# Experts' second product with tokens in the partitions, and expert work dealt out by single products between the counts of a search

**Profiler page.** How to read it: one execution, slowest core, us unless ns; L and a number is a source line. 1 busy time by engine, 2 the same in 40 slices (tenths; PEclk the granted TensorE clock), 3 DMA queues, 4 the chain that set the end, 5 groups by cost and what they waited for, 6 DMA issues and landing times.

```text
span 395.8 us, 7980 instructions; the slowest of 8 cores (393.4 to 395.8 us)
## 1 busy us (share of the span) xinstructions
PE 367.2 (93%) x2847; PEld 248.5 (63%) x2847; DVE 300.3 (76%) x833; ACT 250.7 (63%) x438; POOL 179.7 (45%) x228
## 2 busy tenths in 40 slices
PE   4699999799989989999999999999999889999993
PEld 2467777588878745666666666666665546554551
DVE  3689999998896367697777887777876885687782
ACT  2578767644333567877767876777767674554454
POOL 1276655523320827386786858857474102000003
PEclk9999999999999989999999999999999999999999
DMA  7992000000000000000000000000000000000000
GB/s 167 273 322 87 0 2 1 2 0 2 0 2 0 0 2 2 2 2 0 2 2 2 2 2 0 2 2 2 2 2 0 2 2 2 1 0 1 2 0 26
DMA packets 3750, 9.14 MB, mean 23 GB/s; under 512 B 352, under 2 KB 2144, under 8 KB 3456
## 3 DMA queue, kind: packets, MB, share of 16 engines
q1 hardware_dynamic: 3712, 8.64, 7.5%
HBM read 8.37 MB, written 0.26 MB: 22 GB/s over the span
## 4 chain that ended last, share of the span: by engine, by line
PE 66%; DVE 22%; issue 5%; POOL 2%; ACT 2%; DMA 1%; DVEq 0%; POOLq 0%; SPq 0%; ACTq 0%
PE ps L1445 12%; PE ps L1415 9%; PE ps L1510 9%; PE ps L1566 5%; PE ps L1274 5%; PE ps L1555 4%; DVE probs L1068 4%; PE ps L1275 4%; DVE probs L1075 4%; PE ps L1437 3%; DVE search_halves L1218 2%; DVE fh L985 2%; DVE stats L339 2%; PE ps L1536 2%; PE ps L408 2%
## 5 line engine op out<-in xcount | busy, mean ns | idle before, releaser
L1068 DVE SCALAR_TENSOR_TENSOR probs<-ps,cst 128x1024 f32<-128x1024 f32 x64 | 77.9, 1217 | 31.1 <-PE ps L1445 31.1
L561 POOL TENSOR_TENSOR dense<-dense,cst 128x512 f32<-128x512 f32 x48 | 61.0, 1274 | 61.6 <-ACT dense L832 61.5
L762 ACT ACTIVATE probs<-probs 128x1024 f32<-128x1024 f32 x64 | 67.6, 1056 | 22.6 <-DVE probs L1068 22.6
L1445 PE MATMUL ps<-dense 32*128 32x256 f32 (+1 forms) x512 | 64.7, 525 | 1.5 <-DVE probs L1068 1.1
L1510 PE MATMUL ps<-probs,vx 128*32 128x256 f32 (+1 forms) x1024 | 52.2, 331 | 1.9 <-ACT oT L846 0.9
L1445 PEld LDWEIGHTS ps<-dense 32*128 32x128 f32 x512 | 36.9, 186 | 24.4 <-PE ps L1445 11.0
L1415 PE MATMUL ps<-ax,wqkv 128*128 128x256 f32 x192 | 50.9, 391 | 0.7 <-ACT ax L728 0.7
L1510 PEld LDWEIGHTS ps<-probs,vx 128*32 128x32 f32 x1024 | 27.2, 109 | 27.1 <-issue 6.3
L770 ACT ACTIVATE he<-ps,vec 128x512 f32<-128x512 f32 x32 | 21.9, 687 | 29.3 <-PE ps L1555 29.2
L1075 DVE SCALAR_TENSOR_TENSOR probs<-ps,cst 128x1024 f32<-128x1024 f32 x32 | 38.8, 1214 | 0.1
L1415 PEld LDWEIGHTS ps<-ax,wqkv 128*128 128x128 f32 x192 | 33.4, 192 | 6.7 <-issue 3.0
(11 more groups left out here) (179 smaller groups left out, 734.3 us busy)
## 6 DMA issues: line engine op xcount, KB each, us to landing
w1s<-w_dram SPq DMA_DIRECT2D x1, 2048.0 KB, 13.3
w2s<-w_dram SPq DMA_DIRECT2D x1, 2048.0 KB, 19.0
fh<-ints_dram SPq DMA_DIRECT2D x1, 576.0 KB, 14.5
x<-x_in SPq DMA_DIRECT2D x2, 256.0 KB, 5.1
wts<-weights_in_dram SPq DMA_DIRECT2D x1, 452.0 KB, 5.7
cst<-consts_dram SPq DMA_DIRECT2D x1, 385.5 KB, 5.9
cst<-consts_dram SPq DMA_DIRECT2D x1, 320.0 KB, 6.6
out_dram<-yout SPq DMA_DIRECT2D x1, 256.0 KB, 2.4
```

The source lines that it names most:

```text
L561: pool.tensor_tensor(slots(r), slots(r), cst[:, at:at + T].unsqueeze(1).broadcast_to([P, HALVES, T]), ALU.mult).then_inc(a_qk, 1)
L762: act.activation(p, p, ACT.Exp, scale=SCALE).then_inc(a_pd, 1)
L1068: dve.scalar_tensor_tensor(first_keys(k, pair).rearrange("p (h c) t -> p h (c t)", c=2), ps[:, 2 + 2 * pair:4 + 2 * pair, :].rearrange("p ...
L1445: return pe.matmul(out.rearrange("p (i t) -> p i t", i=2), dense[rows, ring, KEY + j, keys], dense[rows, ring, qs:qs + 2, queries], start= ...
```

**Starting point.**

| what | value |
|---|---|
| median of 3 runs | 397.3 us (396.26 to 397.54) |
| profiled execution: its time | 397.7 us |
| its slowest core's span | 395.8 us (all cores 393.4 to 395.8) |
| TensorE busy | 367.2 us, 93% |
| VectorE busy | 300.3 us, 76% |
| ScalarE busy | 250.7 us, 63% |
| GpSimd busy | 179.7 us, 45% |
| granted clock, by core | 0.990 to 0.998 |

**Reference program.**

```python
B, L, D = (4, 128, 128); E, H = (8, 512); CAPACITY = 6
logits = jnp.einsum('bld,ed->ble', x, gate_weight)
expert_k = B * L * CAPACITY
kth_val = jnp.sort(logits.reshape(-1))[expert_k - 1]
mask = (logits >= kth_val).astype(x.dtype)
gates = logits * mask
h = jax.nn.gelu(jnp.einsum('bld,ehd->bleh', x, w1) + b1, approximate=True)
y = jnp.einsum('bleh,edh->blde', h, w2) + b2.T[None, None]
out = jnp.einsum('blde,ble->bld', y, gates)
...
x = x + _L1_ffn_ref(_layernorm(x, axis=-1), ...)
```

**Modification.** The second product takes the hidden units of 128 tokens as its weights and the expert's weights as its moving operand, four products to a chunk, so that its result has the tokens in the partitions. The transposes of the expert outputs are gone. The bias no longer goes in with the evacuation: the gates are turned, and one product per block of gates and biases is added to the sums. Gated products of experts 0 to 5 come between the expert slots on ScalarE. The last expert is read out of PSUM. TensorE's share between two counts is given in single products (seven to a slot).

```diff
-EARLY = 5
-EARLY_SLOT = CHUNKS + 1
-SLOTS = CHUNKS + 5
+EARLY = 6
+KEPT = EXPERTS - 1
+TURN_SLOT = CHUNKS - 2
+WEIGH_SLOT = CHUNKS - 3
+SLOT_PRODUCTS = 3 + TB
+SLOTS = CHUNKS + 2
...
+        def expert_bank(e, j):
+            return 7 if (e, j) == (KEPT, TB - 1) else 4 + e % 2
+        def bias_bank(j):
+            return 1 if j == TB - 1 else 6
+        def expert_out(e, j):
+            return ye[:, e, j, :] if e < KEPT else ps[:, expert_bank(e, j), j * P:(j + 1) * P]
... ScalarE, in and after the expert slots
-                    act.activation(ye[:, e % 2, :], ps[:, 4 + e % 2, :], ACT.Identity, bias=vec[:, V_B2 + e:V_B2 + e + 1]).then_inc(m_y, 1)
-                if i >= 8 and (i - 8) % EC == 0:
-                    e = (i - 8) // EC
-                    act.wait_ge(m_turn, e + 1)
-                    act.activation(yT[:, e, :, :].rearrange("p n c -> p (n c)"), ps[:, (1, 6)[e % 2], :], ACT.Copy).then_inc(m_yT, 1)
+            def keep_expert(e):
+                if e < KEPT:
+                    act.wait_ge(m_w2, (e + 1) * EC)
+                    act.activation(ye[:, e, :, :].rearrange("p n c -> p (n c)"), ps[:, 4 + e % 2, :], ACT.Copy).then_inc(m_y, 1)
...
             for i in range(SLOTS):
-                if i == EARLY_SLOT:
+                if i == TURN_SLOT:
+                    act.wait_ge(m_turn, 1)
+                    act.activation(gates_T, ps[0:EXPERTS, 1, :], ACT.Copy).then_inc(m_gates, 1)
+                expert_slot(i)
+                if i == WEIGH_SLOT:
                     act.wait_ge(gates_ready, 1)
-                    gated_products(0, EARLY)
-                expert_slot(i)
+                if WEIGH_SLOT <= i < WEIGH_SLOT + EARLY // 2:
+                    gated_products(2 * (i - WEIGH_SLOT), 2 * (i - WEIGH_SLOT) + 2)
+            act.wait_ge(m_bias, 1)
+            act.activation(shares[:, EARLY, :], ps[:, bias_bank(TB - 1), (TB - 1) * P:TB * P], ACT.Copy).then_inc(m_weighed, 1)
             gated_products(EARLY, EXPERTS)
... VectorE, after the search
+            gated_sums(0, EARLY, 0)
+            dve.wait_ge(m_bias, 1)
+            dve.wait_ge(m_sum, EARLY * (TB - 1))
+            most = yout[:, 0:TB - 1, :].rearrange("p n c -> p (n c)")
+            dve.tensor_tensor(most, ps[:, bias_bank(0), 0:(TB - 1) * P], most, ALU.add).then_inc(m_sum, TB - 1)
+            gated_sums(EARLY, EXPERTS, EARLY + 1)
... TensorE
-            def second(c):
+            def second(c, b):
...
-                pe.matmul(ps[:, 4 + e % 2, :], w2s[:, c * P:(c + 1) * P], he[:, c % 4, :], start=(j == 0), stop=(j == EC - 1)).then_inc(m_w2, 1)
+                mm = pe.matmul(ps[:, expert_bank(e, b), b * P:(b + 1) * P], he[:, c % 4, b * P:(b + 1) * P], w2s[:, c * P:(c + 1) * P],
+                               start=(j == 0 and opens), stop=(j == EC - 1 and closes))
...
-            def turn_expert(e):
...
+            def turn_gates():
+                pe.wait_ge(gates_ready, 1)
+                for j in range(TB):
+                    mm = pe.transpose(ps[0:EXPERTS, 1, j * P:(j + 1) * P], gates[:, j * EXPERTS:(j + 1) * EXPERTS], ident)
+                mm.then_inc(m_turn, 1)
+            def gated_bias():
+                pe.wait_ge(m_gates, 1)
+                for j in range(TB):
+                    mm = pe.matmul(ps[:, bias_bank(j), j * P:(j + 1) * P], gates_T[:, j * P:(j + 1) * P], wts[0:EXPERTS, W_B2:W_B2 + P], start=True, stop=True)
+                mm.then_inc(m_bias, 1)
+            def products(lo, hi):
+                for u in range(lo, hi):
+                    i, p = u // SLOT_PRODUCTS, u % SLOT_PRODUCTS
+                    if p < 3 and i < CHUNKS:
+                        first(i, p)
+                    if p >= 3 and 2 <= i < CHUNKS + 2:
+                        second(i - 2, p - 3)
...
-                step = (1, 4)[i] if i < 2 else 2 + i % 2
-                half_slots(at, at + step)
+                step = 1 if i == 0 else 13 if i % ROUNDS == 1 else 9
+                products(at, at + step)
...
-            half_slots(at, 2 * SLOTS)
+            products(at, at + 10)
+            turn_gates()
+            products(at + 10, at + 21)
+            gated_bias()
+            products(at + 21, SLOT_PRODUCTS * SLOTS)
```

More of the change, by code:

```diff
@@ L52 @@
 SIGN = [1, -1, -1, 1, 1, 1, 1, 1]
-ARENA = 43776
+ARENA = 42500
 W_K, W_V, W_R, W_O0 = 0, 128, 256, 384
@@ L62 @@
 W_OT = W_KROPE + HALVES * P
-W_COLS = W_OT + P
+W_B2 = W_OT + P
+W_COLS = W_B2 + P
 WIDE = P + EXPERTS
@@ L67 @@
 V_B1 = V_GATE + EXPERTS
-V_B2 = V_B1 + CHUNKS
-V_COLS = V_B2 + EXPERTS
+V_COLS = V_B1 + CHUNKS
 L_DQ, L_UQ, L_DKV, L_UK, L_UV = 0, 128, 640, 768, 1024
@@ L233, in build @@
         he = cut("he", 4 * MT, ("p (a t) -> p a t", dict(a=4)))
-        ye = cut("ye", 2 * MT, ("p (a t) -> p a t", dict(a=2)))
+        gates_T = cut("gates_T", MT)[0:EXPERTS, :]
         search_halves = cut("search_halves", 1024)
@@ L240, in build @@
         used[0] = after_experts
-        shares = cut("shares", EXPERTS * P, ("p (e t) -> p e t", dict(e=EXPERTS)))
+        shares = cut("shares", (EXPERTS + 1) * P, ("p (e t) -> p e t", dict(e=EXPERTS + 1)))
         yout = cut("yout", MT, ("p (n c) -> p n c", dict(n=TB)))
-        yT = cut("yT", EXPERTS * MT, ("p (e n c) -> p e n c", dict(e=EXPERTS, n=TB)))
+        ye = cut("ye", KEPT * MT, ("p (e n c) -> p e n c", dict(e=KEPT, n=TB)))
         consts_in, ident_in, tables_in, weights_in, x_first_in, x_second_in, x_rest_in, latent_in = sem("consts_in"), sem("identity_in"), sem("tables_in"), sem("weights_in"), sem("x_first_in"), sem("x_second_in"), sem("x_rest_in"), sem("latent_in")
@@ L442, in build @@
         m_w1, m_gelu, m_w2 = sem("p4_w1_done"), sem("p4_gelu_ready"), sem("p4_w2_done")
-        m_y, m_turn, m_yT, m_sum, m_weighed, m_added, stored = sem("p4_expert_out_ready"), sem("p4_expert_out_turned"), sem("p4_expert_outT_ready"), sem("p4_gated_sums"), sem("p4_gated_products"), sem("p4_gated_products_added"), sem("p4_out_stored")
+        m_y, m_turn, m_gates, m_bias, m_sum, m_weighed, m_added, stored = sem("p4_expert_out_kept"), sem("p4_gates_turned"), sem("p4_turned_gates_ready"), sem("p4_gated_bias_done"), sem("p4_gated_sums"), sem("p4_gated_products"), sem("p4_gated_products_added"), sem("p4_out_stored")
+        def expert_bank(e, j):
[4 more added lines that the diff above has]
+            return ye[:, e, j, :] if e < KEPT else ps[:, expert_bank(e, j), j * P:(j + 1) * P]
         xv = x_in.rearrange("(n p) c -> p n c", p=P)
@@ L465, in _ @@
             sp.dma_start(w2s, w2_in).then_inc(w2_loaded, 16)
-            sp.wait_ge(m_sum, EXPERTS * (TB - 1))
-            sp.wait_ge(m_added, EXPERTS)
+            sp.wait_ge(m_sum, (EXPERTS + 1) * (TB - 1))
+            sp.wait_ge(m_added, EXPERTS + 1)
             sp.dma_start(outv, yout).then_inc(stored, 16)
@@ L630, in _ @@
             last_rstd(NT - 1)
[L631 to L635, removed]
+            for n in range(EXPERTS + 1):
+                pool.wait_ge(m_weighed, n + 1)
+                if n:
+                    pool.wait_ge(m_added, n)
+                pool.tensor_tensor(yout[:, TB - 1, :], shares[:, n, :], yout[:, TB - 1, :] if n else x[:, TB - 1, :], ALU.add).then_inc(m_added, 1)
         @block.scalar
@@ L771, in expert_slot @@
                 if i >= 6 and (i - 6) % EC == 0:
-                    e = (i - 6) // EC
+                    keep_expert((i - 6) // EC)
+            def keep_expert(e):
+                if e < KEPT:
                     act.wait_ge(m_w2, (e + 1) * EC)
-                    if e >= 2:
-                        act.wait_ge(m_turn, e - 1)
-                    act.activation(ye[:, e % 2, :], ps[:, 4 + e % 2, :], ACT.Identity, bias=vec[:, V_B2 + e:V_B2 + e + 1]).then_inc(m_y, 1)
-                if i >= 8 and (i - 8) % EC == 0:
-                    e = (i - 8) // EC
-                    act.wait_ge(m_turn, e + 1)
-                    act.activation(yT[:, e, :, :].rearrange("p n c -> p (n c)"), ps[:, (1, 6)[e % 2], :], ACT.Copy).then_inc(m_yT, 1)
+                    act.activation(ye[:, e, :, :].rearrange("p n c -> p (n c)"), ps[:, 4 + e % 2, :], ACT.Copy).then_inc(m_y, 1)
             def phase3(s, par):
@@ L851, in gated_products @@
                 for e in range(lo, hi):
-                    act.wait_ge(m_yT, e + 1)
-                    act.activation(shares[:, e, :], yT[:, e, TB - 1, :], ACT.Copy,
-                                   scale=gates[:, (TB - 1) * EXPERTS + e:(TB - 1) * EXPERTS + e + 1]).then_inc(m_weighed, 1)
-            for i in range(SLOTS):
-                if i == EARLY_SLOT:
+                    if e < KEPT:
+                        act.wait_ge(m_y, e + 1)
+                    else:
+                        act.wait_ge(m_w2, (e + 1) * EC)
+                    at = (TB - 1) * EXPERTS + e
+                    act.activation(shares[:, e if e < EARLY else e + 1, :], expert_out(e, TB - 1), ACT.Copy,
+                                   scale=gates[:, at:at + 1]).then_inc(m_weighed, 1)
+            for i in range(SLOTS):
```

(75 more changed lines are left out.)

**Effect.** Run time went down by 1.5%.

The changed kernel takes 391.3 us (median of 4 runs, 390.69 to 391.32) against 397.4 us before: the ratio is 0.985, with a 95% interval of 0.983 to 0.987, so 6.1 us less. The slowest core's span went from 395.8 us to 389.5 us.

The account below looks back on a forecast made before the run. It took the last 65 us as bounded by TensorE's expert work and VectorE's 17 counts beside it; gains 1.1 + 2 + 3.2 = 6.3 us, less half a microsecond, gave 391.5 us, from 389.5 to 394.3.

Parts of the forecast that it names:

- TensorE's work: TensorE in the experts' stretch: 3.5 us of turns go, gates, bias and narrower products come in; net 1.1 us less.
- The estimate for the narrow products: Second product on TensorE: four narrow ones take 0.89 us against 0.86 us for a wide one; 32 add 1 us.
- The eight turns: Transposes of expert outputs on TensorE: all eight go, 0.44 us each, 3.5 us gained.
- the turned gates with the gated bias: New TensorE work: turning the gates 0.45 us, four 128-column f32 products for the bias 0.9 us.
- Waits, forecast 2 us: TensorE idles 2.5 us for counts, VectorE 7.1 us for sums; most should go with nine-product steps, taken as 2 us.
- The tail, forecast 3.2 us: From the last second product's end to the last add: 4.4 us before, 1.2 us afterwards, so 3.2 us less.
- VectorE's other sums: VectorE after the last count: needs about 9.4 us against TensorE's 9.8 us of products left, so no hold-up.
- Half a microsecond off for late gelus: Discount of half a microsecond from the 6.3 us gain, for late gelus and new misalignments.
- The way to slower, exposed f32 weight loads: Second product's f32 weight loads not hidden: 0.04 us for each of 256, 10 us, time 401 us; slower had chance 0.04.

Follow-up runs that it names:

- dealing alone: Kernel before the change, second product cut in four by tokens and TensorE's share between counts given in single products, turns and bias kept: 395.8 us, ratio 0.995.

**Why the prediction was nearly right, and where its terms were off.**

The main cause of the 6.1 us: TensorE no longer waits for late counts (3.3 us), and the tail behind the last second product is 2.9 us shorter. The removal of the turns, the most visible part of the change, gains TensorE 3.1 us ahead of the last second product (seven at 0.44 us), but the narrow products (1.0 us) and the gates' turn and bias (1.7 us) take nearly all of it back. The forecast of 391.5 us (measured 391.3) is closer than its terms: it had too much for TensorE's work and for the tail and too little for the waits, and that these misses nearly cancel is luck.

- **TensorE's work, forecast 1.1 us less: about 0.3 us less.** With the whole change, the last second product ends 3.6 us earlier; with the fine dealing alone, put into the old kernel, it gains 3.3 us net of the price of cutting, so the rest is 0.3 us. The estimate for the narrow products was right: four took 0.89 us against 0.86 us for a wide one. Two others were not. The eight turns were all put down as TensorE's gain, but the eighth (0.44 us) lies behind the last second product, so the forecast counted it here and again in the tail. And the turned gates with the gated bias were put at 1.35 us and took 1.7 us: 0.44 us for the turn, 1.08 us for the bias, and some 0.2 us until the next product came on.
- **Waits, forecast 2 us: 3.3 us. This is the step that failed.** It said that "TensorE idles 2.5 us for the counts", and took that for what there was to gain. A count is late when its small matmul has to wait for VectorE's values, and each of the seven late counts cost 0.16 us more than its idling. From the start of the product ahead to the start of the one behind it is 0.28 us with a ready count and 0.73 us with a late one, 0.45 us more, of which 0.29 us is shown as idle; the rest is the overhang of the product ahead, which the records call busy. So the waits were 2.46 + 7 x 0.16 = 3.6 us, of which the changed kernel, with one late count, still has 0.3 us. Two experiments bear this out. The old kernel with the dealing alone gains 3.3 us in TensorE's work; the changed one, with TensorE's work between the counts given again in half slots (three first or four second products at once), has nine late counts and 2.7 us of idling, its last second product ends 3.9 us later, and it takes 394.8 us.
- **The tail, forecast 3.2 us: 2.9 us.** What is left after the last second product was forecast at 1.2 us and is 1.6 us. GpSimd ends it, 0.7 us behind VectorE: its first add took 2.63 us instead of 0.54 us and its nine adds then run one after another. With VectorE's run of sums cut from 18 to 3 the first add takes 0.46 us, and the tail is 1.25 us, close to the forecast. The early gated products are the larger part of the gain: with all of them put behind ScalarE's last expert slot, GpSimd's last add comes 2.1 us later, the tail is 3.7 us, only 0.7 us less than before, and the kernel takes 393.8 us. As forecast, VectorE's other sums did not hold the end up: it idles 1.8 us before its last three. The forecast treated the nine adds as done in passing and never laid their 0.60 us each beside the end.
- **Half a microsecond off for late gelus.** None was late: from the attention's last turn to the last second product the only idle time shown for TensorE is 0.15 us, before a count, and the last twelve narrow products run from 382.15 to 384.99 us without a gap. The sum without that discount (6.3 us) is close to what the traces show from the attention's last turn to the last add (61.3 us before, 54.9 us after: 6.4 us). The medians differ by 6.1 us, and the moment at which a core comes to that turn varies by 2 to 3 us among the cores of a run.
- **The way to slower, exposed f32 weight loads.** It did not come about. A load of 128x128 f32 lasts 191 ns in the records, yet the eight pairs of load and matmul that four narrow products make take 0.89 us, 0.111 us a pair, against 0.86 us for the wide product's two pairs. That is 0.03 us for eight loads, where the forecast's way to slower had 0.04 us for each. The Trainium skill's page "TensorE: Matmul & The Clock Gate", in "The mechanism", says that TensorE pulls a load ahead of running matmuls if it goes to other rows of the array or to the background weight buffer. Loads and matmuls use all 128 rows here, so the trace agrees with the second way and not with a need for other rows.

The parts add up only if a shared price is counted once. From the attention's last turn to the last add, the dealing alone, in the old kernel, saves 2.3 us, the layout with its new tail but half slots 2.9 us, and both together 6.4 us. Each of the two alone pays the 1.0 us for products of 128 columns, which both together pay once. The traces also account for the 0.2 us that is left. With half slots the new layout waits longer for counts than the old one (nine late, 4.1 us in all, against seven, 3.6 us), which takes 0.5 us from its 2.9; and its tail is 1.3 us instead of 1.6, as GpSimd's first add is held for less time, which puts 0.3 us in.

**What to carry to other kernels.**

Where an engine that always has work has to stop at fixed points for another one's results, give it its work in pieces small enough to match the other's round; the idle column of TensorE's rows understates what late results cost by the matmul's overhang at each stop (0.16 us here), so read start to start. A stage is done when the slowest of its last chains is done: count the small adds at the far end, times their own pace, before calling them hidden. And when something leaves the critical engine, ask on which side of the last wait each copy of it lay, so that none is counted twice.

**What the runs showed of the hardware that was not expected.**

GpSimd's f32 add of two SBUF tensors (0.45 us alone) is held off while VectorE runs scalar_tensor_tensor with two f32 SBUF tensors back to back. With 18 of them in a row (4.8 us) the add took 2.63 us and ended 0.3 us after the last one, on all eight cores. With TensorE's work between the counts given in half slots again it began 0.7 us later in VectorE's run and took 1.95 us, again to 0.3 us after the end. Begun after the run, or with a run of only 3 that was over, it took 0.45 us. Beside a run of just three such sums an add took no more than 0.60 us, and VectorE was held too: in the kernel before, a sum begun 0.14 us after an add took 0.54 us instead of 0.35. So it is the unbroken run that holds GpSimd for long. The Trainium skill's page "SBUF — State Buffer", in "Who interferes with whom", states that a VectorE instruction with two SBUF inputs contends with a GpSimd instruction that reads SBUF; the trace agrees. That page also says that whoever starts first holds the port for one whole instruction; no run here shows why GpSimd does not get in between two of VectorE's instructions.

VectorE's sums followed each other every 0.27 us (4.03 us for 15), though one lasts 0.36 us in the records; for a chain of them it is the pace that counts.
